# Two blocks of each later weight unit are formed on chip instead of stored and loaded

## The edit

The blocks of positions 2 and 5 are no longer stored to DRAM, except for stage O. The other five are, and `load` brings them in two transfers of three and two blocks. The new function `resum` lets VectorE form position 2 as block 3 minus block 0, and position 5 as block 1 minus block 2, at each later use; it stands right behind each `assemble`. A new semaphore `v_re` orders it against TensorE and against the next load of the slot. The ring's slots are laid out anew so that the five loaded blocks lie side by side.

```diff
+PLACE = (1, 2, 0, 3, 4, 6, 5)
...
-    cw = {"A": dram("cw_a", [8, P, 7, 1024], BF16, "Internal"),
+    cw = {"A": dram("cw_a", [8, P, 5, 1024], BF16, "Internal"),
...
@@ pe_program, summed
+            elif pos in (2, 5):
+                t.wait_ge(v_re, 2 * d["n_re"] + (1 if pos == 2 else 2))
...
@@ dve_program
+        def resum(u):
+
+            if u >= len(units) or units[u]["asm"] or units[u]["st"] == "O":
+                return
+            d, n = units[u], 2 * units[u]["n_re"]
+            v.wait_ge(m_w[u % 2][0], 16 * (d["n_ld"] + 1))
+            consumed(v, u - 2, 0)
+            consumed(v, u - 2, 1)
+            tt(blk(u, 2), blk(u, 3), blk(u, 0), ALU.subtract).then_inc(v_re, 1)
+            v.wait_ge(v_re, n + 1)
+            tt(blk(u, 5), blk(u, 1), blk(u, 2), ALU.subtract).then_inc(v_re, 1)
...
@@ stage_bc of VectorE; the same line in stage_a, stage_fgu, stage_fd and after stage_o
                 assemble(u0 + i + 1)
+                resum(u0 + i + 1)
...
@@ pool_program, raw
+                    elif o["st"] != "O":
+                        g_.wait_ge(v_re, 2 * o["n_re"] + 2)
...
@@ sp_program, load
+            if o["st"] != "O" and not o["asm"]:
+                q_.wait_ge(v_re, 2 * o["n_re"] + 2)
...
-            c0, c1 = (0, 4) if sub == 0 else (4, 7)
+            c0, c1 = (0, 3) if sub == 0 else (3, 5)
             sz = 768 if d["st"] == "FD" else 1024
-            q_.dma_start(RG[:, u % 2, c0:c1, 0:sz], cw[d["st"]][d["idx"]][:, c0:c1]
+            q_.dma_start(RG[:, u % 2, c0 + 1:c1 + 1, 0:sz], cw[d["st"]][d["idx"]][:, c0:c1]
                          ).then_inc(m_w[u % 2][sub], 16)
...
@@ save
-                q_.dma_start(dst[:, 2:7], src[:, 2:7, 0:sz]).then_inc(m_save[u % 2], 16)
+                q_.dma_start(dst[:, 2:5], src[:, 3:6, 0:sz]).then_inc(m_save[u % 2], 16)
```

More of the change, by code:

```diff
@@ L54, in build_nc @@
           "FD": dram("dw_fd", [8, P, 4, 768], I32)}
-    cw = {"A": dram("cw_a", [8, P, 7, 1024], BF16, "Internal"),
-          "BC": dram("cw_bc", [16, P, 7, 1024], BF16, "Internal"),
+    cw = {"A": dram("cw_a", [8, P, 5, 1024], BF16, "Internal"),
+          "BC": dram("cw_bc", [16, P, 5, 1024], BF16, "Internal"),
           "O": dram("cw_o", [8, P, 7, 1024], BF16, "Internal"),
-          "FGU": dram("cw_fgu", [12, P, 7, 1024], BF16, "Internal"),
-          "FD": dram("cw_fd", [8, P, 7, 768], BF16, "Internal")}
+          "FGU": dram("cw_fgu", [12, P, 5, 1024], BF16, "Internal"),
+          "FD": dram("cw_fd", [8, P, 5, 768], BF16, "Internal")}
     c_xn = dram("c_xn", [P, 4, 4, L], BF16, "Internal")
@@ L152, in build_nc @@
     v_asm = sem("v_asm")
+    v_re = sem("v_re")
     v_st1 = sem("v_st1")
@@ L197, in build_nc @@
     n_ld = [0, 0]
-    n_asm = 0
+    n_asm = n_re = 0
     first_step = []
@@ L215, in build_nc @@
             units.append(dict(st=st, idx=idx, last=last, ends=ends, head=head, asm=asm,
-                              n_asm=n_asm, n_ld=n_ld[len(units) % 2], saves=0, sums=0))
+                              n_asm=n_asm, n_re=n_re,
+                              n_ld=n_ld[len(units) % 2], saves=0, sums=0))
             if asm:
                 n_asm += 1
-            else:
+            elif st != "O":
+                n_re += 1
+            if not asm:
                 n_ld[(len(units) - 1) % 2] += 1
@@ L255, in blk @@
     def blk(u, i, m=None, nk=8):
+        if units[u]["st"] == "O":
+            return RG[:, u % 2, i]
         if units[u]["st"] == "FD":
-            return RG[:, u % 2, i, 0:768]
+            return RG[:, u % 2, PLACE[i], 0:768]
         if m is None:
-            return RG[:, u % 2, i]
-        return RG[:, u % 2, i, 512 * m:512 * (m + 1)]
+            return RG[:, u % 2, PLACE[i]]
+        return RG[:, u % 2, PLACE[i], 512 * m:512 * (m + 1)]
     def consumed(e, u, sub):
@@ L818, in stage_a @@
                 assemble(u0 + q + 1)
+                resum(u0 + q + 1)
                 v.wait_ge(p_pos[6], mx + 1)
@@ L1004, in stage_fd @@
                     assemble(u0 + step // 2 + 1)
+                    resum(u0 + step // 2 + 1)
                 v.wait_ge(p_pos[6], mq + 1)
@@ L1093, in dve_program @@
                 assemble(u0 + 8)
+                resum(u0 + 8)
             elif st == "FGU":
@@ L1423, in raw @@
                         g_.wait_ge(v_asm, 5 * o["n_asm"] + 5)
-                g_.dma_start(RG[:, u % 2, 0:2, 0:sz], src[:, 0:2]).then_inc(m_raw[u % 2], 16)
+                    elif o["st"] != "O":
+                        g_.wait_ge(v_re, 2 * o["n_re"] + 2)
+                g_.dma_start(RG[:, u % 2, 1:3, 0:sz], src[:, 0:2]).then_inc(m_raw[u % 2], 16)
                 g_.dma_start(STG[:, u % 2, 0:sz], src[:, 2]).then_inc(m_raw[u % 2], 16)
@@ L1609, in load @@
                 stored(d)
-            c0, c1 = (0, 4) if sub == 0 else (4, 7)
+            if d["st"] == "O":
+                c0, c1 = (0, 4) if sub == 0 else (4, 7)
+                q_.dma_start(RG[:, u % 2, c0:c1], cw["O"][d["idx"]][:, c0:c1]
+                             ).then_inc(m_w[u % 2][sub], 16)
+                return
+            c0, c1 = (0, 3) if sub == 0 else (3, 5)
             sz = 768 if d["st"] == "FD" else 1024
-            q_.dma_start(RG[:, u % 2, c0:c1, 0:sz], cw[d["st"]][d["idx"]][:, c0:c1]
+            q_.dma_start(RG[:, u % 2, c0 + 1:c1 + 1, 0:sz], cw[d["st"]][d["idx"]][:, c0:c1]
                          ).then_inc(m_w[u % 2][sub], 16)
@@ L1634, in save @@
                 q_.wait_ge(m_raw[u % 2], 48 * d["saves"])
-                q_.dma_start(dst[:, 0:2], src[:, 0:2, 0:sz]).then_inc(m_sraw[u % 2], 16)
+                q_.dma_start(dst[:, 0:2], src[:, 1:3, 0:sz]).then_inc(m_sraw[u % 2], 16)
             else:
                 q_.wait_ge(v_asm, 5 * d["n_asm"] + 5)
-                q_.dma_start(dst[:, 2:7], src[:, 2:7, 0:sz]).then_inc(m_save[u % 2], 16)
+                q_.dma_start(dst[:, 2:5], src[:, 3:6, 0:sz]).then_inc(m_save[u % 2], 16)
         def save_both(u):
```

## The computation

```python
# x: [8, 4096, 1024]; INNER = 2048, HIDDEN = 3072
xn = rmsnorm(layernorm(x)) * norm_w
u = (xn @ in_w.T + in_b) * sigmoid(xn @ gate_w.T + gate_b)      # stage A
b, c, d = u @ b_w.T + b_b, u @ c_w.T + c_b, u @ d_w.T + d_b      # stage BC
h[t] = a * h[t-1] + b[t],   a = exp(-softplus(a_log))
x = x + layernorm(x) + (c * h + d) @ out_w.T + out_b             # stage O
z = layernorm(x)
x = x + (silu(z @ w_gate.T / 127) * (z @ w_up.T / 127)) @ w_down.T / 127   # FGU, FD
```

## Baseline

| What | Value |
|---|---|
| Time of three runs | 3008.61, 3128.54 and 3227.71 us (median 3128.54) |
| Profiled execution | 2998.3 us; span of its slowest core 2996.8 us |
| Spans of the eight cores | 2967.7 to 2996.8 us, granted clock 0.954 to 0.961 |
| PE busy | 2670.7 us (89%) |
| DVE, ACT, POOL busy | 1652.3 (55%), 908.0 (30%), 913.4 us (30%) |
| DMA traffic | 569.03 MB, mean 190 GB/s |
| Chain that ended last | PE 60%, DMA 16%, DVE 10%, issue 6%, POOL 3% |

### One profiled run, no edit

The page is one execution under the profiler, slowest core; times in us unless marked ns, Lnnn a source line. Parts: engine busy times, 40 slices in busy tenths (PEclk is TensorE's granted clock), DMA queues, the critical chain, the costliest instruction groups (busy, mean ns, idle before and its releaser), DMA issues.

```text
span 2996.8 us, 41581 instructions; the slowest of 8 cores (2967.7 to 2996.8 us)
## 1 busy us (share of the span) xinstructions
PE 2670.7 (89%) x11984; PEld 1173.7 (39%) x11984; DVE 1652.3 (55%) x2398; ACT 908.0 (30%) x1487; POOL 913.4 (30%) x783
## 2 busy tenths in 40 slices
PE   5769877889999996788897799999999999899999
PEld 2324333334444442233343344444444444344443
DVE  1457565744566536753677355774556644852542
ACT  2234311213412123351352154221441113341441
POOL 2004242421311114333546321433221121533333
PEclk9879988899999998899999999999999999999999
DMA  9979988775444676559757955667545566558227
GB/s 170 206 217 203 229 187 195 199 243 186 151 173 169 205 202 167 170 166 231 203 157 200 253 178 183 209 201 241 168 158 171 170 215 204 174 164 274 83 88 235
DMA packets 208556, 569.03 MB, mean 190 GB/s; under 512 B 19920, under 2 KB 64976, under 8 KB 187344
## 3 DMA queue, kind: packets, MB, share of 16 engines
q1 hardware_dynamic: 177504, 509.74, 52.9%
q0 software_dynamic: 30832, 56.63, 12.8%
HBM read 461.96 MB, written 160.96 MB: 208 GB/s over the span
## 4 chain that ended last, share of the span: by engine, by line
PE 60%; DMA 16%; DVE 10%; issue 6%; POOL 3%; SPq 2%; ACT 2%; DVEq 0%; POOLq 0%; ACTq 0%
PE pb L301 59%; DMA c_w<-e 3%; DMA c_x<-s 3%; DMA s<-c_x 2%; DMA e<-x 2%; DMA y<-s 2%; DVE ring L665 2%; DVE e L665 2%; POOL s L1408 1%; DMA f_d<-dw_d 1%; DVE s L665 1%; DMA ring<-dw_a 1%; DVE xn2b L665 1%; DMA s<-x 1%; PE pb L337 1%
## 5 line engine op out<-in xcount | busy, mean ns | idle before, releaser
L301 PE MATMUL pb<-u,ring 128*128 128x512 bf16 x4480 | 1018.0, 385 | 61.7 <-DVE s L872 36.7
L301 PEld LDWEIGHTS pb<-u,ring 128*128 128x128 bf16 x4480 | 441.8, 99 | 614.8 <-issue 107.7
L665 DVE TENSOR_TENSOR s<-pb,s 128x512 f32<-128x512 f32 x608 | 413.5, 689 | 459.6 <-PE pb L301 398.4
L301 PE MATMUL pb<-xn,ring 128*128 128x512 bf16 x1792 | 398.7, 385 | 39.1 <-DVE xn L665 31.6
L301 PE MATMUL pb<-xn2a,ring 128*128 128x512 bf16 x1344 | 317.9, 397 | 71.2 <-DVE s L665 25.8
L1107 ACT ACTIVATE s<-pb 128x512 f32<-128x512 f32 x320 | 188.9, 596 | 540.0 <-PE pb L301 519.1
L1408 POOL TENSOR_TENSOR s<-s 128x512 f32<-128x512 f32 x144 | 181.9, 1267 | 488.7 <-ACT s L1109 240.5
L301 PE MATMUL pb<-xn2b,ring 128*128 128x512 bf16 x1344 | 298.0, 380 | 18.8 <-DVE s L665 9.0
L1408 POOL TENSOR_TENSOR ch<-s 128x512 bf16<-128x512 f32 x96 | 132.2, 1380 | 501.9 <-DVE s L665 413.9
L301 PEld LDWEIGHTS pb<-xn,ring 128*128 128x128 bf16 x1792 | 176.8, 99 | 259.6 <-issue 57.4
L1109 ACT ACTIVATE s<-pb,s_bias 128x512 f32<-128x512 f32 x192 | 131.9, 687 | 430.9 <-PE pb L301 430.0
(11 more groups left out here) (129 smaller groups left out, 2252.8 us busy)
## 6 DMA issues: line engine op xcount, KB each, us to landing
ring<-cw_bc SPq DMA_DIRECT2D x48, 1024.0 KB, 5.1
ring<-cw_bc SPq DMA_DIRECT2D x48, 768.0 KB, 5.1
s<-c_x SPq DMA_DIRECT2D x142, 256.0 KB, 5.4
ring<-cw_o SPq DMA_DIRECT2D x32, 1024.0 KB, 6.4
c_x<-s SPq DMA_DIRECT2D x128, 256.0 KB, 6.9
ring<-cw_o SPq DMA_DIRECT2D x32, 768.0 KB, 6.4
ring<-cw_a SPq DMA_DIRECT2D x24, 1024.0 KB, 5.2
ring<-cw_fgu SPq DMA_DIRECT2D x24, 1024.0 KB, 5.1
```

The costliest lines, as they stand in the source:

```text
L301: return t.matmul(out, lhsT, rhs, start=start, stop=stop, skip_group_check=True)
L665: return v.tensor_tensor(out, a, b, op)
```

## Forecast, written ahead of the run

TensorE was taken to bound the later passes, while in the first engines wait for transfers. The terms gave 2998 - 16 + 8 = 2990 us, a few us more in timing, so 3000 us, range 2960 to 3090 us.

## Timing with the edit

Change in run time: -1.1%.

The changed kernel took 2967.48 us in the median of its runs, and 2964.8 us in the profiled one. Its time is 0.9889 of the kernel before, with a 95% interval of 0.986 to 0.9918.

A forecast was written before the change was run, and what follows sets the result against it.

The forecast's parts named there:

- That the later loads buy nothing: Later passes, BC of second and fourth: TensorE is the bound, DMA busy only 0.51, so fewer bytes buy nothing.
- The term of the first uses: First uses of weights: 10 us off BC of the first pass, perhaps 6 us more in FGU and FD.
- only part of the waits goes by bytes: BC of the first pass: 42 us of transfers go, but only 10 us is taken off the end.
- perhaps 6 us more: The other first uses, in FGU and FD: a gain of perhaps 6 us.
- That the new blocks are ready in time: Later uses: subtractions fit VectorE's idle time; position 2 of the next unit runs about 5 us after they can start.
- The term taken back: Where VectorE also normalises next tokens: evictions before position 6 late by a microsecond in some tens of steps, 8 us back.
- The total of 195 us of busy time: VectorE, whole kernel: 208 added subtractions of 0.95 us each, about 195 us, most of it fitting in idle time.
- The rival of a delay of 0.7 us at each of the 104 later units, 73 us in all: Later units: subtractions ahead of VectorE's evictions delay TensorE, about 3070 us; chance 0.12 for slower by over 2%.
- Within 2%: Whole kernel: time changes by no more than 2% either way, chance 0.73.

## Looking back

### Why the gain was in the stores, and why a part of it was paid back

**Cause of the outcome.** The kernel became faster, 0.9889 of before (0.986 to 0.9918), because its first uses of the weights store five blocks instead of seven. With these stores cut alone and all loads left full, without subtractions, the ratio was 0.9839. With the full stores put back, and the shorter loads and the subtractions kept, it was 1.0071. So the stores give 1.6%, and the rest of the change costs something between 0.5% and 0.7%. Half of what the first uses gained (19.9 of 39.8 us) is in stage BC of the first pass (295.8 to 275.9 us), where TensorE waited less for VectorE's evictions (31.5 to 18.5 us in the median of the eight cores), and where the two engines that evict waited less for small transfers beside the weights: ScalarE for loads of x 27.2 instead of 39.1 us, VectorE for stores of c_w 25.7 instead of 36.4 us (medians of the eight cores). With other bytes stored in place of the two blocks all three waits were back, at 34.4, 42.6 and 38.5 us. That the late evictions come from these waits is read from the three moving together; no run removed such a wait alone.

**That the later loads buy nothing: right.** The forecast said that TensorE bounds the later passes and fewer bytes are worth nothing there. With the loads shortened and no subtractions, BC of the second, third and fourth pass lasted 200.3, 210.7 and 200.3 us, exactly as before. Those loads were 53.4 of the 75.4 MB that the change removes (569.03 MB before, 547.01 MB with the stores cut alone, 493.61 MB after). Over the whole kernel, too, shorter loads without subtractions (2952.08 to 2954.02 us) took no less than full loads (2950.93 to 2959.6 us).

**The term of the first uses: right in kind, too small by more than half.** The forecast took 10 us for BC of the first pass and 6 us for the other first uses, 16 us in all. The stages measured 19.9 us and 4.2 + 7.5 + 8.2 = 19.9 us, so 39.8 us. The failed step was that "only part of the waits goes by bytes". It looked at two waits (28.5 us on the stores of c_w, 18.1 us on the saving of weights) and scaled a part of them. But the two blocks are issued on the same queue as the loads of x and the stores of c_w, and with them every one of these landed later: 9.8 us with seven blocks stored against 6.5 us with five for x, 8.4 against 6.2 us for c_w. When 512 KB per unit were stored from another tile, which no slot waits for, the stage went from 275.9 back to 298.0 us, the loads of x to 9.9 us and TensorE's waits for evictions to 34.4 us, while GpSimd's waits for a slot stayed low (2.2 us; 17.8 us in the kernel before, medians of the eight cores). It is traffic in the way of others, not a ring slot held longer. In the Trainium skill, the page "DMA: Bandwidth & Descriptors", section "Issuing engines are not separate DMA queues", says that transfers started by the scalar, sync or gpsimd engine run on the same 16 DMA engines and interleave; this trace agrees, as the unchanged 512 KB loads of raw weights on GpSimd's queue landed in 8.7 instead of 9.8 us once the stores on the sync engine's queue had shrunk.

**The clock, not in the forecast.** On the slowest core of each run, 9.2 of the 25.0 us by which BC of the first pass became shorter are the same matmuls at a higher granted clock (0.88 to 0.92; busy 233.92 to 224.74 us), and 15.8 us are idle time of TensorE. In the medians of the eight cores busy time gives 4.9 us (0.90 to 0.92) and idle time 16.3 us, so the clock is the smaller part. The forecast counted idle time alone. At the full 2.4 GHz, as in the later BC stages, there is no such second part.

**The FD stages of the first pair.** Here GpSimd adds the old values that it loads. The waits of GpSimd in the first of them, before:

```profile
POOL s L1408 <- DMA s<-c_x: 50.0, 14, 10.2
POOL s L1408 <- ACT s L1107: 10.3, 5, 5.3
```

and after:

```profile
POOL s L1437 <- ACT s L1136: 25.5, 10, 6.3
POOL s L1437 <- DMA s<-c_x: 24.7, 7, 7.4
```

The wait for these loads from DRAM halves, a part of it turns into waits for ScalarE (both together went from 60.3 to 50.2 us), and the stage goes from 103.8 to 96.3 us. The landing times say less here: 6.1 to 5.4 us for these loads, 8.0 to 8.3 us for the stores beside them, in the median. The forecast had lumped this stage, with a DMA share above 0.9, into "perhaps 6 us more". Putting the full stores back brought it to 103.4 us. The same stage also measured 99.7 us where only the stores of BC were changed, so some 3 us of scatter must be allowed for. That it is the bytes and not the slot was tried for BC only and stays open here.

**That the new blocks are ready in time: wrong in the third pass.** The forecast argued from averages that a step of 13.6 us with VectorE busy for 8.8 us has room for 1.9 us more. Its numbers were off (BC of the second pass takes 200.3 us with VectorE busy for 131.80, so 12.5 and 8.2 us for each of 16 steps, and one subtraction took 0.69 us in the median and not 0.95), but the fault was the average. In the third pass half of the steps also normalise the tokens of the next pass. This is VectorE's and TensorE's trace of the changed kernel there (start, duration, engine, line, operation):

```profile
1836.10 1.38 DVE L677 TENSOR_TENSOR e<-e 128x512 f32<-128x512 f32 x1
...
1837.58 1.57 DVE L747 SCALAR_TENSOR_TENSOR xn<-e,s_vec 128x512 bf16<-128x512 f32 x1
...
1839.07 0.68 DVE L677 TENSOR_TENSOR s<-pb,s 128x512 f32<-128x512 f32 x1
...
1839.92 1.72 DVE L907 TENSOR_TENSOR_SCAN s<-s_a,s 128x512 f32<-128x512 f32 x1 [0.17 <-DVE s L677]
...
1841.75 0.15 DVE L911 COPY s_h<-s 128x1 f32<-128x1 f32 x1
...
1841.99 2.06 DVE L677 TENSOR_TENSOR ring<-ring 128x1024 bf16<-128x1024 bf16 x2
...
1843.40 7.07 PE L311 MATMUL pb<-u,ring 128*128 128x512 bf16 x32 [1.28 <-DVE ring L677]
```

VectorE has no pause between these lines beyond 0.17 us and some 0.1 us. The subtractions come last in the queue and TensorE waits 1.28 us for the first of them. Later in the same group of steps the order of the queue makes an eviction late, and then the blocks again:

```profile
1864.46 5.34 PE L311 MATMUL pb<-u,ring 128*128 128x512 bf16 x24 [1.53 <-DVE s L897]
1871.53 7.07 PE L311 MATMUL pb<-u,ring 128*128 128x512 bf16 x32 [1.73 <-DVE ring L677]
```

Over that BC stage TensorE waited 6.0 us for the blocks of the ring and 3.9 us for evictions (before: none and 2.5 us):

```profile
PE pb L311 <- DVE ring L677: 6.0, 4, 1.7
PE pb L311 <- DVE s L897: 3.9, 6, 1.5
```

That is 7.4 of the 8.4 us that the stage lost. In the second and fourth pass TensorE never waited for the blocks, and the forecast was right on that. There 3.3 and 3.6 us were lost, most of them to evictions that VectorE made later, for which TensorE had not waited before. In the second pass:

```profile
PE pb L311 <- DVE s L897: 2.5, 4, 0.6
```

The forecast had expected late evictions only where VectorE normalises the next tokens.

**The term taken back: 8 us forecast, 17.6 us measured.** With the subtractions left out alone, all four stages came back (200.3, 210.7, 200.3 and 90.8 us), so the subtractions are the whole of it. What failed was the rule by which the forecast placed the cost: it counted late evictions in the normalising steps alone, and nothing for late blocks. The total of 195 us of busy time was too high (150.6 us measured), and said little: less than an eighth of it reached TensorE.

**The rival of a delay of 0.7 us at each of the 104 later units, 73 us in all: no.** It did not come; the four later stages that changed lost 17.6 us together, and the other stages of later uses lost nothing in sum.

**Sum.** Both terms were more than doubled: 39.8 - 17.6 = 22 us instead of 16 - 8 = 8 us from these stages, and by the ratio 1.1% of 2998 us, about 33 us, in all (in the two profiled runs the last stage begins 26.4 us earlier on the median core). The errors, 24 us too little gain and 10 us too little loss, partly cancel, which is luck. "Within 2%" held, and the measured median of 2967.48 us lies inside the range from 2960 to 3090 us, near its lower end, but the predicted 3000 us is 32 us above it.

### What to carry to other kernels

Split a change that moves bytes by the stages in which they move: two blocks less per unit were worth 20 us as stores where DMA stood at 0.8 beside a waiting TensorE, and nothing as loads where TensorE was 98 to 99% busy. A store that nobody waits for still delays the small transfers behind and beside it, so compare the landing times of those, not only the waits on the store itself. Added work for an engine with 66 to 69% load is judged in its fullest step, from the timeline, not by the stage's average; here the best of both would form the blocks outside the normalising steps, which was not tried.

### What the runs showed of the hardware

- A stage at a granted clock of 0.88 gave back more than its idle time: with 15.8 us less idle time the same matmuls ran 9.2 us faster at 0.92, on the slowest core of each run. In the medians of the eight cores BC of the first pass had 66 to 70 us of idle time at a clock of 0.90 in the three kernels with the larger stores, and 50 to 51 us at 0.92 to 0.93 in the three with the smaller ones.
- One subtraction of two 128x1024 bf16 blocks takes 0.69 us in the median, but up to 1.60 us in BC of the fourth pass. In the third pass the pair took 1.49 us in one step, where GpSimd was idle, and, while GpSimd was at work, 2.83 us in another:

```profile
1787.80 1.49 DVE L677 TENSOR_TENSOR ring<-ring 128x1024 bf16<-128x1024 bf16 x2
...
1793.05 1.26 POOL L1437 TENSOR_TENSOR ch<-s 128x512 bf16<-128x512 f32 x1 [18.18 <-DVE s L677]
...
1852.92 3.39 POOL L1437 TENSOR_TENSOR ch<-s 128x512 bf16<-128x512 f32 x2
...
1854.03 2.83 DVE L677 TENSOR_TENSOR ring<-ring 128x1024 bf16<-128x1024 bf16 x2
...
1856.27 1.72 POOL L1437 TENSOR_TENSOR e<-e 128x512 f32<-128x512 f32 x1
```

In the Trainium skill, the page "SBUF — State Buffer", section "SBUF: two separate sides", says that a VectorE operation with two SBUF inputs and a GpSimd operation that reads SBUF exclude each other on a shared pair of ports, for a whole instruction. These lines agree with it, but no run took GpSimd's work away to show it.
